# A state-space and feed-forward kernel: the causal convolution moved to TensorE as diagonal matrices

### What does this kernel compute?

```python
def _mamba(x, in_w, conv_w, conv_b, xproj_w, dt_w, dt_b, A_log, Dp, out_w):
    xz = jnp.einsum('bld,ed->ble', x, in_w)
    xh, z = jnp.split(xz, 2, axis=-1)                      # 512 channels each
    xp = jnp.pad(xh, ((0, 0), (D_CONV - 1, 0), (0, 0)))    # D_CONV = 4
    xc = jax.lax.conv_general_dilated(xp, conv_w.T[:, None, :], (1,), 'VALID',
         dimension_numbers=('NWC', 'WIO', 'NWC'), feature_group_count=di) + conv_b
    xc = jax.nn.silu(xc)
    dt, Bm, Cm = jnp.split(jnp.einsum('bld,ed->ble', xc, xproj_w), [32, 48], axis=-1)
    delta = jax.nn.softplus(jnp.einsum('blr,dr->bld', dt, dt_w) + dt_b)
    # per state s of 16: h = h * exp(delta * A) + delta * B * xc;  y += h * C
    y = (y + xc * Dp) * jax.nn.silu(z)
    return jnp.einsum('bld,od->blo', y, out_w)

x = _layernorm(x + concat(mamba(x[..., :256]), mamba(flip(x[..., 256:]))))
x = _layernorm(x + (silu(x @ wg.T) * (x @ wu.T)) @ wd.T)   # hidden 1536
```

### Which lines change?

The eight groups of 128 channels (two blocks, four groups) each get four 128 x 128 diagonal matrices of their halved taps, made once at the start by VectorE. TensorE multiplies xh, shifted by the tap, with them and sums the four taps in PSUM. This gives two new jobs, V0 and V1, in each half step, with places in the ring of banks. ScalarE copies the sums out with the bias. `taps` and `conv_add` are gone, and the tanh and silu of the second pair come one step (for silu: step 5 in place of 6) earlier.

```diff
@@ -34,10 +34,10 @@
 
 MISC = 3
 JOBS = {
-    0: [("O", "fin"), ("Z0", "scan"), ("Z1", "scan"), ("P", "front"), ("T0", "ffn"), ("T1", "ffn"),
+    0: [("V0", "front"), ("V1", "front"), ("O", "fin"), ("Z0", "scan"), ("Z1", "scan"), ("P", "front"), ("T0", "ffn"), ("T1", "ffn"),
         ("D0", "front"), ("D1", "front"), ("G0", "ffn"), ("G1", "ffn"), ("G2", "ffn"), ("G3", "ffn"),
         ("X0", "ahead"), ("G4", "ffn"), ("X1", "ahead"), ("G5", "ffn")],
-    1: [("G6", "ffn"), ("G7", "ffn"), ("G8", "ffn"), ("G9", "ffn"), ("O", "fin"), ("Z0", "scan"), ("Z1", "scan"),
+    1: [("G6", "ffn"), ("G7", "ffn"), ("V0", "front"), ("G8", "ffn"), ("V1", "front"), ("G9", "ffn"), ("O", "fin"), ("Z0", "scan"), ("Z1", "scan"),
         ("P", "front"), ("G10", "ffn"), ("G11", "ffn"), ("D0", "front"), ("D1", "front"), ("W0", "ffn"),
         ("W1", "ffn"), ("X0", "ahead"), ("X1", "ahead")],
 }
@@ -157,6 +157,7 @@
         down_w = sb("down_w", [P, FT, DIM])
         ident = sb("ident", [P, P])
         conv_ws = sb("conv_ws", [P, NQ, DT, TAPS])
+        conv_d = sb("conv_d", [P, NQ, DT, TAPS, P])
         conv_bs = sb("conv_bs", [P, NQ, DT])
         dt_bs = sb("dt_bs", [P, NQ, DT])
         a_neg = sb("a_neg", [P, NQ, DT, NS])
@@ -203,7 +204,7 @@
 
         s_w_small = sem("small_weights_loaded")
         s_w_ffn = sem("ffn_weights_loaded")
-        s_prep = sem("small_weights_scaled")
+        s_half = sem("conv_weights_halved")
         s_a = sem("A_exponentiated")
         s_ffn_prep = sem("ffn_weights_scaled")
         s_zero = sem("carry_and_halo_zeroed")
@@ -225,9 +226,7 @@
         s_carry = sem("carry_saved")
         s_xh = sem("xh_ready")
         s_halo = sem("halo_saved")
-        s_taps = sem("taps_ready")
-        s_pairs = sem("tap_pairs_added")
-        s_conv = sem("conv_added")
+        s_diag = sem("conv_diagonals_ready")
         s_xth = sem("xc_tanh_ready")
         s_xc = sem("xc_ready")
         s_exp = sem("softplus_exp_ready")
@@ -375,7 +374,7 @@
 
         @block.tensor
         def _(pe):
-            pe.wait_ge(s_prep, 1)
+            pe.wait_ge(s_diag, 1)
             pe.wait_ge(s_w_small, 16 * (2 * 9 + 1))
 
             def mm(out_, lhsT, rhs, k, n):
@@ -428,6 +427,15 @@
                             last = mm(misc[:, j.bank, b, :], zs[:, k, b * P:(b + 1) * P], out_w[:, qf, k, :], k, DT)
                     last.then_inc(s_filled[j.bank], 1)
 
+                def conv(j2):
+                    j = job(f"V{j2}")
+                    freed(pe, MiscJob(c - 1 + hh, 1 - hh, f"X{j2}", CH))
+                    for i in range(2):
+                        d = 2 * j2 + i
+                        for k in range(TAPS):
+                            last = mm(misc[:, j.bank, i, :], conv_d[:, qn, d, k, :], xh[:, d, k:k + T], k, TAPS)
+                    last.then_inc(s_filled[j.bank], 1)
+
                 def xproj():
                     j = job("P")
                     pe.wait_ge(s_xc, 2 * un + 2)
@@ -478,6 +486,8 @@
                 for s in range(NS):
                     if "ffn" in parts and hh == 1 and s < 4:
                         gate_up(s + 6)
+                    if "front" in parts and s in (1, 2):
+                        conv(s - 1)
                     if "fin" in parts and s == 4:
                         project_out()
                     if "scan" in parts and s in (5, 6):
@@ -559,19 +569,21 @@
                 def save_halo():
                     nc.scalar.copy(halo[:, qn, :, :], xh[:, :, T:T + TAPS - 1]).then_inc(s_halo, 1)
 
-                def taps(i, uu, q):
-
-                    if not (early(c, 0) and hh == 0):
-                        act.wait_ge(s_conv, 4 * uu + i)
-                    for k in range(TAPS):
-                        last = nc.scalar.activation(tmp4[:, k, :], xh[:, i, k:k + T], ACT.Identity,
-                                                    bias=conv_bs[:, q, i:i + 1] if k == TAPS - 1 else 0.0,
-                                                    scale=conv_ws[:, q, i, k:k + 1])
-                    last.then_inc(s_taps, 1)
+                def conv_out(j2):
+
+                    j = MiscJob(c, hh, f"V{j2}", CH)
+                    filled(act, j)
+                    if j2 == 0:
+                        act.wait_ge(s_halo, un + 1)
+                    for i in range(2):
+                        d = 2 * j2 + i
+                        last = nc.scalar.activation(xh[:, d, 0:T], misc[:, j.bank, i, :], ACT.Identity,
+                                                    bias=conv_bs[:, qn, d:d + 1])
+                    last.then_inc(s_freed[j.bank], 1)
 
                 def xc_tanh(j2):
 
-                    act.wait_ge(s_conv, 4 * un + 2 * j2 + 2)
+                    freed(act, MiscJob(c, hh, f"V{j2}", CH))
                     if not (early(c, 0) and j2 == 0):
                         act.wait_ge(s_xc, 2 * un + j2)
                     nc.scalar.activation(th_x[:, :, :], xh[:, 2 * j2:2 * j2 + 2, 0:T], ACT.Tanh).then_inc(s_xth, 1)
@@ -653,10 +665,10 @@
                         if s == 0:
                             xh_out(1, un, MiscJob(c - 1 + hh, 1 - hh, "X1", CH))
                             save_halo()
-                        if s in (1, 2, 3):
-                            taps(s, un, qn)
-                        if s in (3, 5):
-                            xc_tanh((s - 3) // 2)
+                        if s in (2, 3):
+                            conv_out(s - 2)
+                        if s in (3, 4):
+                            xc_tanh(s - 3)
                         if s == 8:
                             dt_b_c_out()
                     if s == 3 and hh == 0 and not early(c, 2):
@@ -691,7 +703,6 @@
                     if "ahead" in parts and s == 15:
                         xh_halo()
                         xh_out(0, u + 2, MiscJob(c, hh, "X0", CH))
-                        taps(0, u + 2, hh)
 
             def step(c):
                 for hh in (0, 1):
@@ -758,13 +769,6 @@
                     pool.wait_ge(s_skip, u)
                     nc.gpsimd.tensor_tensor(zs[:, :, :], zs[:, :, :], xc[:, qn, :, :], ALU.mult).then_inc(s_gated, 1)
 
-                def conv_add(i):
-                    n = 4 * un + i
-                    pool.wait_ge(s_taps, n + 1)
-                    nc.gpsimd.tensor_tensor(tmp4[:, 0:2, :], tmp4[:, 0:2, :], tmp4[:, 2:4, :], ALU.add).then_inc(s_pairs, 1)
-                    pool.wait_ge(s_pairs, n + 1)
-                    nc.gpsimd.tensor_tensor(xh[:, i, 0:T], tmp4[:, 0, :], tmp4[:, 1, :], ALU.add).then_inc(s_conv, 1)
-
                 def delta_and_du(j2):
 
                     pair = slice(2 * j2, 2 * j2 + 2)
@@ -782,8 +786,6 @@
                 for s in range(NS):
                     if "scan" in parts:
                         dbu_of(s)
-                    if "front" in parts and s in (0, 2, 3, 4):
-                        conv_add((0, 2, 3, 4).index(s))
                     if s == 3 and hh == 0 and not early(c, 2):
                         rstd_steps((c - 2, 1))
                     if "fin" in parts and s == 3:
@@ -815,9 +817,14 @@
             dve.wait_ge(s_w_small, 16 * (2 * 9 + 1))
             nc.vector.tensor_scalar(in_w[:, :, :, DI:], in_w[:, :, :, DI:], 0.5, None, ALU.mult)
             nc.vector.tensor_scalar(conv_ws[:, :, :, :], conv_ws[:, :, :, :], 0.5, None, ALU.mult)
-            nc.vector.tensor_scalar(conv_bs[:, :, :], conv_bs[:, :, :], 0.5, None, ALU.mult)
+            nc.vector.tensor_scalar(conv_bs[:, :, :], conv_bs[:, :, :], 0.5, None, ALU.mult).then_inc(s_half, 1)
+            dve.wait_ge(s_half, 1)
+            for q in range(NQ):
+                for d in range(DT):
+                    for k in range(TAPS):
+                        nc.vector.tensor_scalar(conv_d[:, q, d, k, :], ident[:, :], conv_ws[:, q, d, k:k + 1], None, ALU.mult)
             dve.wait_ge(s_a, 1)
-            nc.vector.tensor_scalar(a_neg[:, :, :, :], a_neg[:, :, :, :], -1.0, None, ALU.mult).then_inc(s_prep, 1)
+            nc.vector.tensor_scalar(a_neg[:, :, :, :], a_neg[:, :, :, :], -1.0, None, ALU.mult).then_inc(s_diag, 1)
             dve.wait_ge(s_zero, 2)
 
             def norm_stats(which, cc, src, job):
@@ -960,8 +967,8 @@
                         residual()
                         if hh == 0:
                             norm_stats(0, c - 1, res, MiscJob(c, 0, "O", CH))
-                    if "front" in parts and s in (4, 6):
-                        xc_silu((s - 4) // 2)
+                    if "front" in parts and s in (4, 5):
+                        xc_silu(s - 4)
                     if "scan" in parts and s in (7, 8):
                         z_silu(s - 7)
                     if "ffn" in parts and hh == 1 and s == 14:
@@ -1011,7 +1018,7 @@
         "w_gateT": get["w_gate"].T, "w_upT": get["w_up"].T, "w_downT": get["w_down"].T,
         "ident_in": np.eye(P, dtype=np.float32),
     }
-    nc = bacc.Bacc("TRN2", target_bir_lowering=False, num_devices=1)
```

(1 more changed line is left out.)

### What did one profiled run look like?

How to read it: one execution, slowest core, us unless ns; L and a number is a source line. 1 busy time by engine, 2 the same in 40 slices (tenths; PEclk the granted TensorE clock), 3 DMA queues, 4 the chain that set the end, 5 groups by cost and what they waited for, 6 DMA issues and landing times.

```text
span 6567.9 us, 67491 instructions
## 1 busy us (share of the span) xinstructions
PE 4986.6 (76%) x15104; PEld 3008.4 (46%) x15104; DVE 6017.8 (92%) x7239; ACT 3499.3 (53%) x8834; POOL 4380.0 (67%) x2509
## 2 busy tenths in 40 slices
PE   4578777777777787777787777777777777787777
PEld 2344444445444454444454444444444544444444
DVE  6999999999999999999999999999999999999994
ACT  5555555555555555555555555555555555555552
POOL 5676766766766767767667667676676676666762
PEclk7789888889888898988888888988888988889898
DMA  3111111111111111111111111111111111111110
GB/s 125 46 45 52 54 49 54 52 40 55 51 50 53 45 52 53 49 54 54 39 56 52 50 51 45 50 55 48 54 52 42 53 50 53 53 46 50 53 49 20
DMA packets 341603, 336.91 MB, mean 51 GB/s; under 512 B 40032, under 2 KB 321760, under 8 KB 341280
## 3 DMA queue, kind: packets, MB, share of 16 engines
q1 hardware_dynamic: 341280, 334.14, 17.6%
HBM read 315.13 MB, written 18.87 MB: 51 GB/s over the span
## 4 chain that ended last, share of the span: by engine, by line
DVE 47%; issue 16%; POOL 16%; PE 11%; ACT 6%; DVEq 1%; DMA 0%; SPq 0%; POOLq 0%; ACTq 0%
DVE states L857 20%; DVE states L869 13%; PE misc L382 8%; POOL states L754 6%; DVE du L928 5%; PE y L382 3%; POOL tmp L764 3%; DVE states L877 3%; ACT dA L535 2%; POOL hid L780 2%; DVE xc L913 2%; POOL zs L759 2%; POOL du L775 1%; DVE zs L898 1%; DVE stats L827 1%
## 5 line engine op out<-in xcount | busy, mean ns | idle before, releaser
L754 POOL TENSOR_TENSOR states<-du,b_rows 128x1024 f32<-128x1024 f32 x1024 | 2632.2, 2576 | 993.9 <-DVE states L877 529.1
L857 DVE TENSOR_TENSOR_SCAN states<-dA,carry,states 128x256 f32<-128x256 f32 x4096 | 2825.4, 731 | 380.8 <-ACT dA L535 234.9
L382 PE MATMUL y<-states,ident 128*128 128x512 f32 x3072 | 1865.3, 739 | 1090.0 <-DVE states L877 694.4
L535 ACT ACTIVATE dA<-delta,a_neg 128x256 f32<-128x256 f32 x4096 | 1730.1, 467 | 588.5 <-DVE states L857 585.4
L869 DVE TENSOR_TENSOR states<-states,c_rows 128x1024 f32<-128x1024 f32 x1024 | 1740.3, 1699 | 0.3 <-ACT carry L540 0.3
L382 PEld LDWEIGHTS y<-states,ident 128*128 128x128 f32 x3072 | 651.7, 226 | 1883.5 <-DVE states L877 782.6
L382 PE MATMUL misc<-xnT,gate_w 128*128 128x256 f32 x3072 | 785.8, 402 | 199.8 <-DVE th_g L904 126.9
L382 PE MATMUL misc<-down_w,hid 128*128 128x512 f32 x1536 | 756.3, 646 | 66.9 <-DVE th_g L904 66.9
L382 PEld LDWEIGHTS misc<-xnT,gate_w 128*128 128x128 f32 x3072 | 610.6, 201 | 425.0 <-DVE th_g L904 140.6
L540 ACT COPY carry<-states 128x4 f32<-128x4 f32 x1024 | 197.4, 193 | 1101.4 <-DVE states L857 1100.0
L780 POOL TENSOR_TENSOR hid<-th_g,up_f 128x256 f32<-128x256 f32 x384 | 343.2, 894 | 652.0 <-DVE th_g L904 652.0
(11 more groups left out here) (64 smaller groups left out, 4321.3 us busy)
## 6 DMA issues: line engine op xcount, KB each, us to landing
b_rows<-bc_scratch SPq DMA_DIRECT2D x1024, 128.0 KB, 2.9
c_rows<-bc_scratch SPq DMA_DIRECT2D x1024, 128.0 KB, 3.0
x_in<-xT_dram SPq DMA_DIRECT2D x64, 256.0 KB, 2.7
res<-x_dram SPq DMA_DIRECT2D x32, 512.0 KB, 4.3
out_dram<-xn SPq DMA_DIRECT2D x32, 512.0 KB, 3.0
gate_w<-w_gateT_dram SPq DMA_DIRECT2D x1, 3072.0 KB, 11.4
up_w<-w_upT_dram SPq DMA_DIRECT2D x1, 3072.0 KB, 18.5
down_w<-w_downT_dram SPq DMA_DIRECT2D x1, 3072.0 KB, 26.1
```

The costliest lines, as they stand in the source:

```text
L382: return nc.tensor.matmul(out_, lhsT, rhs, start=(k == 0), stop=(k == n - 1), skip_group_check=True)
L535: nc.scalar.activation(dA[:, pair_bank(hh, s, d // 2), d % 2, :], delta[:, hh, d, :], ACT.Exp, scale=a_neg[:, hh, d, s:s + 1]).then_inc(s_ ...
L754: nc.gpsimd.tensor_tensor(states[:, slot_of(hh, s), :, :], du[:, hh, :, :], rows, ALU.mult).then_inc(s_dbu, 1)
L857: last = nc.vector.tensor_tensor_scan(slot, dA[:, pair_bank(hh, s, d // 2), d % 2, :], slot, carry[:, hh, s, d:d + 1], ALU.mult, ALU.add)
```

### What were the times without the change?

| | before |
|---|---|
| median of three runs | 6,581.12 us |
| span of the profiled execution | 6,567.9 us |
| VectorE (DVE) busy | 6,017.8 us (92%) |
| TensorE (PE) busy | 4,986.6 us (76%) |
| GpSimd (POOL) busy | 4,380.0 us (67%) |
| ScalarE (ACT) busy | 3,499.3 us (53%) |
| chain that ended last, by engine | DVE 47%, issue 16%, POOL 16%, PE 11%, ACT 6% |
| of it POOL tmp L764 (convolution) | 3% |
| ScalarE's tap copies L567, busy | 335.3 us (768 without bias), 151.0 us (256 with bias) |

### Did it help?

Slower: a run takes 3.5% more time than it did.

| | before | after |
|---|---|---|
| median (runs) | 6,580.53 us (4) | 6,807.55 us (4), 6,801.71 to 6,817.83 |
| ratio to before, 95% interval | | 1.0346 (1.0331 to 1.0360) |
| span of the profiled execution | 6,567.9 us | 6,816.0 us |
| VectorE, TensorE, GpSimd, ScalarE busy | 6,017.8 / 4,986.6 / 4,380.0 / 3,499.3 us | 6,027.6 / 5,394.5 / 3,491.0 / 3,138.3 us |

What follows compares the result with a forecast made beforehand. The prediction took VectorE, busy 92% of the span, to bound the kernel. Gains of 280 us, less 130 us for the stall and some 6 us for diagonals, net about 145 us, gave 6,435 us, range 6,310 to 6,580.

Steps and rivals of the forecast that it cites:

- 136 us lost: Forecast losses: 130 us for VectorE waiting behind V1's late fill in 32 chunks, some 6 us for diagonals at the start.
- VectorE bounds the kernel: Whole span: VectorE is busy 92%, fed by the other engines, and stands idle 380.8 us ahead of its scans.
- VectorE meets GpSimd less often when GpSimd has less to do, 150 us back: VectorE's products and sums lose about 990 us to overlap with GpSimd; GpSimd loses about 15% of its work, returning 150 us.
- The gains that I added up to 280 us: Sum of 150 us from less overlap with GpSimd and 130 us of VectorE's idle time ahead of its scans.
- the 130 us of idle time that I expected back: Ahead of VectorE's scans: 130 us of 381 us idle time would return, most of it from waits for GpSimd's products.
- The overlap term of 150 us: VectorE's element-wise work beside GpSimd's: 150 us back of about 990 us, as GpSimd loses about 15% of its work.
- The stall at the shared bank: Second half step: V1 shares G7's bank, freed in VectorE's step 3; wait up to 6 us, charged 4 us, 130 us total.
- TensorE's work: Convolution on TensorE: 2,048 added instructions, eight taking 1.99 us, so about 510 us, mostly into its idle time.
- The 32 diagonals: At the start of the kernel: making the diagonals costs some 6 us.
- The way to end slower that I named: TensorE's lower clock doubles V1's fill; wait grows to 10 us per chunk, about 6,640 us; chance of any slower result 0.19.

### Why was the prediction wrong?

**The main cause.** ScalarE executes in the order of its program, and the change put two waits ahead of dA, the factor that VectorE, busy 88 to 92% of the span, needs for its next scan. (a) In half step 1 ScalarE copies the second convolution result (V1) out of PSUM before it makes dA of step 4; VectorE frees V1's bank only in its step 3, the step just ahead, so TensorE fills it late. (b) The tanh of the second pair of channel groups now stands a step earlier in both half steps, and waits for VectorE's silu of the first pair, which reads the buffer that this tanh overwrites. With both put behind dA, the convolution still on TensorE, the kernel took 6,489.2 us; with both as the change has them it took 6,807.6 us. That is 319.6 us between the two (each against its own runs of before), more than the whole loss of 227 us. With the copy moved alone it was 6,635.4 us, with the tanh moved alone 6,587.9 us. The measured loss splits into 116.5 us gained, 24 us lost to the convolution on TensorE and 319.6 us lost to the two waits, where I had forecast 280 us gained and 136 us lost.

**That VectorE bounds the kernel** and that idle time ahead of its scans is what moves the time was right: it is busy 6,027.6 us after and 6,017.8 us before, and its idle time ahead of the scans grew from 380.8 to 619.8 us.

**The step that said "VectorE meets GpSimd less often when GpSimd has less to do, 150 us back" failed.** With GpSimd's additions left out and all else as before, GpSimd was busy 840 us less and VectorE's product with C took 1,707 ns against 1,699 ns. After the change it took 1,770 ns. I had treated the overlaps as chance meetings in proportion to GpSimd's load. A reading that agrees with these means is that they are tied to the releases: with less to do, GpSimd waits longer for VectorE's pair sums, which free its slots (529.1 us before, 623.1 us without the additions, 640.3 us after the change), and starts its next product at that moment, just ahead of VectorE's next one. I didn't test this by moving a release. The Trainium skill, "SBUF — State Buffer", section "Who interferes with whom", says that a VectorE instruction with two SBUF inputs contends with a GpSimd instruction that reads SBUF, that the shared port pair is an exclusive lock, and that issue order decides who blocks. The trace agrees: the product took 2.29 us when a GpSimd product had begun 1.14 us ahead of it, and ended 1.08 us after that one; alone it took 1.19 us. The scan, one of whose inputs is in PSUM, stays at 729 to 731 ns in every kernel.

**The gains that I added up to 280 us were 116.5 us.** With the additions and three of four tap copies left out of the kernel before it took 6,459.7 us against 6,576.2 us. Of the 130 us of idle time that I expected back, 96 us came from the additions alone. The overlap term of 150 us gave 5 us of VectorE's busy time (6,017.8 - 6,013.1). Three of four tap copies less on ScalarE, 304 us of its busy time (3,489.1 - 3,185.0), made the kernel 6 us faster (6,465.7 - 6,459.7); that kernel ran at a lower granted clock (0.864 against 0.882), so 6 us is not a clean price.

**The stall at the shared bank was seen, and its charge was somewhat small.** I described the chain (bank freed in step 3, fill of 4 us, copies, dA) and charged 4 us per chunk, 130 us. The trace has 6.43 us of idle time in step 4 of half step 1 against 1.31 us before, 5.1 us more, and moving the copy alone gave back 168 us. Part of the difference is the fill, 4.85 us on the mean in place of 4 us: it took 3.72 us at a granted clock of 1.00 (2.4 GHz) in 9 of the 27 middle chunks, and 5.41 us at a mean of 0.68 in the other 18, and VectorE's wait behind it was 5.3 us and 7.0 us. With only a quarter of the matmuls fill and wait both shrank by 2.82 us, the wait to 3.61 us, and the kernel took 6,681.8 us, still 106 us above before. In both kernels the wait is the mean fill and 1.6 us more: it is for the most part a fill that starts late, beyond what the two scans (1.38 us) that VectorE still has in hand cover. No run gave V1 another place in the ring of banks.

**The earlier tanh was charged at nothing.** That the tanh of the second pair moves from step 5 to step 4 was known before the prediction, but no term of the sum stands for it: the prediction doesn't say that the silu of the first pair stays in step 4 and that both use one buffer, th_x. It costs 2.08 us of idle time in each half step (0.16 us and 0 before). Moving it back alone gave 215.5 us, more than these waits (64 x 2.0 = 128 us). The whole idle time ahead of the scans fell by 197 us (619.8 to 422.5 us) and VectorE's busy time by 33 us (6,027.6 to 5,994.9 us). Beyond the tanh's own wait, the idle time that went is in step 4 of half step 1 (34 us) and in steps 11 and 12 of half step 0 (42 us). Both waits are longer in the chunks with the slow fill at a clock of 0.68 (7.0 us and 4.66 us, against 5.3 us and 2.49 us), and the move took these chunks from 18 of 27 to 1. Why it did is open.

**TensorE's work was sized right and cost little.** 510 us were predicted, 523.5 us were measured. Well placed it costs about 24 us: the kernel with both waits moved was 92.6 us faster than before, against 116.5 us for the one that has no convolution on TensorE. These 24 us are a difference of two kernels at different granted clocks (0.915 and 0.864). The 32 diagonals took 6.4 us at the start (predicted 6). The change also sets `dynamic_dma_scratch_size=1024`; every kernel with the convolution on TensorE has it, so it is no part of the 319.6 us, and what it costs alone wasn't measured.

**The way to end slower that I named** (fill doubled by a lower clock, wait of 10 us, 6,640 us) had the right engine and bank, and half of the cause. The clock was lower in that stretch in 18 of the 27 middle chunks, but the fill took 5.41 us and not 8, and the wait was 7.0 us and not 10. Its own terms also give 6,627 us (6,581 - 280 + 320 + 6) and not 6,640 us; the 6,807.6 us came about with the tanh and with gains 164 us smaller.

### What carries over to other kernels?

Before moving work to an idle engine, list for each engine in program order what now stands ahead of the instruction that the bounding engine needs next, and ask of each what it waits for. That the engine is often idle does not help: ScalarE was busy 46% of the span, and yet a wait of 7.99 us ahead of one of its copies left VectorE idle for 6.99 us. When work gets shorter and its successors are pulled a step forward, check each buffer that they share; a step of slack can be worth more than the work that was saved (215.5 us against 116.5 us here). Relief of GpSimd gave back here 96 us of VectorE's idle time, and next to nothing of its overlap with VectorE, so don't count that in proportion to its load.

### What did the runs show of the hardware that was not expected?

TensorE's clock within the two fills of one half step, busy time of each engine and the granted clock (PEclk) in two stretches of the kernel after:

```profile
core 0: us, PE busy (x) PEld busy (x) DVE busy (x) ACT busy (x) POOL busy (x), PEclk, DMA share, GB/s
3093.70:3097.50 3.80, 3.80 (x20) 3.32 (x19) 3.80 (x5) 0.07 (x1) 2.31 (x3) 1.00 0.14 41
3103.00:3108.50 5.50, 5.47 (x17) 4.51 (x18) 1.28 (x2) 0.03 (x1) 3.03 (x2) 0.69 0.17 24
```

16 instructions of the same shapes took 3.62 us in the first and 5.41 us in the second, where the mean granted clock of 0.69 is a mix of both levels (2.4 and 1.2 GHz). TensorE had been at work up to 2.18 us ahead of the second fill and then stood idle for the bank. V0's fill in half step 1, with no idle time ahead of it, took 3.62 us in all 27 middle chunks. Of V1's, behind 2.2 us of idle time, 18 took 5.41 us and 9 took 3.72 us in this kernel; in the kernel with both waits moved the one at 2950.81 took 3.73 us, and 2 of 27 took 5.41 us. With a quarter of the matmuls, where 3.2 us of idle time stand ahead, the mean granted clock was 0.50 in 26 of 27. So idle time ahead of the fill and a lower clock in it go together, but 2.2 us of it do not settle the clock. What makes one chunk differ from another is open.

One more: VectorE's busy time follows where instructions stand more than how loaded GpSimd is. It was 6,017.8 us with GpSimd at 67% and 6,013.1 us at 55%, with only the additions left out. Among the kernels with the whole convolution on TensorE, all with GpSimd at 51 to 54%, it ran from 5,970.9 us (tanh of half step 1 moved back) to 6,042.3 us (copy alone moved), with the same instructions. Such differences of up to 71 us come on top of any wait that is moved.
